# Two gated cross-attention and expert layers: inputs packed per partition, context work first, work moved between VectorE, ScalarE and GpSimd

### Which function is being tuned?

```python
# x, ctx_1024: (32, 128, 256)
x = x + tanh(g_xattn[0]) * retention(layernorm(x), ctx, ctx, Wq, Wk, Wv)
#   q, k = x @ Wq, ctx @ Wk;  rotated: x * cos + rot(x) * sin;  (q k^T * decay) @ (ctx @ Wv)
x = x + tanh(g_ffn[0]) * moe(layernorm(x), Wg, bg, We, be)
#   softmax gate, top 2 of 8, y = sum of gate_e * (x @ We[e]^T + be[e])
x = x + tanh(g_xattn[1]) * attention(ctx, layernorm(x), ctx, Wk, bk, Wq, bq, Wc, bc)
#   16 heads of 16 channels, softmax, output projection
x = x + tanh(g_ffn[1]) * mixed_attention(layernorm(x), Wq, Wk, Wv, ...)
#   pooled = x.mean(tokens); logits = relu(pooled @ Wg1 + bg1) @ Wg2 + bg2; top 2 of 4, softmax
#   W = w1 * W[first] + w2 * W[second] for each of q, k, v; 16-head self-attention; @ Wo + bo
```

### Which lines change?

1. Every input of a core, activations, context, weights and tables, is one DRAM tensor of 128 rows, and each DMA takes a stretch of columns of it. x and the transposed context come two batches at a time, and the small weights come with the masks.
2. The lists of steps and the banks are written anew. The key and value products of the context of all four batches come earlier, and `a_kt`, `a_v` and `c_km` have four buffers in place of two. There are 3 warm-up matmuls in place of 2.
3. The rotation's sums move from GpSimd (two operations per rotation) to VectorE. VectorE now does one product of full width, two of half width and one sum of full width, where it did two products of full width.
4. The normalised x of stages c and d is made by GpSimd in one operation, in place of a small VectorE operation and one on ScalarE.
5. Of the three mixed matrices the one for v is made from two scaled copies by ScalarE and a sum by GpSimd, in place of a scaled copy by ScalarE and a multiply-add by VectorE.
6. `select` goes from GpSimd to ScalarE. The two small products of `c_z2` and `e_z2` on VectorE become one, since the attention product writes its output in another order. The probabilities lie in the memory of the raw expert weights.

```diff
-WARM = 2
+WARM = 3
...
+PACK = {
+    "x": [("x0", D), ("x1", D)],
+    "k": [("wk0", KT * D), ("ctxt0", D), ("ctxt1", D)],
+    "masks": [
...
+    "turn_k": [("turn_k", 3 * P), ("wv0", KT * D)],
+    "k1": [("wk1", KT * D), ("ctxt2", D), ("ctxt3", D)],
+    "q": [("wq0", KT * D), ("turn_q", 3 * P)],
+    "x2": [("x2", D), ("x3", D)],
...
-        warm.0 a_k.0 a_tr.0 a_q.0 a_v.0 a_k.1 a_r.0 a_v.1 a_tr.1 a_o.0 a_q.1 c_k.0 c_k.1 a_k.2 c_k.2 b_tr.0 a_r.1 a_v.2 a_tr.2
-        a_o.1 b_g.0 a_q.2 b_m0.0 a_k.3 a_v.3 b_w.0 b_tr.1 b_m1.0 b_g.1 a_tr.3 b_be.0 a_r.2 a_q.3 b_m2.0 a_o.2 b_m3.0 b_m1.1
...
+        warm.0 a_k.0 a_tr.0 a_k.1 a_v.0 a_q.0 a_tr.1 a_v.1 c_k.0 a_r.0 c_k.1 a_o.0 a_v.2 a_k.2 a_k.3 a_tr.2 a_v.3 b_tr.0 a_q.1
+        b_g.0 a_tr.3 a_q.2 a_r.1 b_m0.0 a_o.1 a_r.2 a_q.3 a_o.2 b_w.0 b_m1.0 b_be.0 a_r.3 b_m2.0 b_tr.1 a_o.3 b_m3.0 b_g.1
...
-        in_x.0 in_masks.0 in_ctxt.0 in_k.0 in_turn_k.0 in_q.0 in_turn_q.0 in_v.0 in_small.0 in_x.1 in_ctxt.1 in_we0.0 in_we1.0
-        in_k1.0 in_x.2 in_ctxt.2 in_we2.0 in_we3.0 in_q1.0 in_rows.0 in_x.3 in_ctxt.3 in_ctx.0 in_mix.0 e_out.0 e_out.1 e_out.2
-        e_out.3
+        in_x.0 in_masks.0 in_k.0 in_turn_k.0 in_q.0 in_k1.0 in_x2.0 in_we0.0 in_we1.0 in_rows.0 in_we2.0 in_we3.0 in_q1.0
+        in_ctx.0 in_mix.0 e_out.0 e_out.1 e_out.2 e_out.3
...
-                if s in ("a_ka", "a_qa"):
-
-                    k = s[2]
-                    tab = {"k": a_ktab, "q": a_qtab}[k]
-                    dst = {"k": a_kt, "q": a_qt}[k][now]
-                    after(pool, f"a_{k}.free", t + 1)
-                    after(pool, "a_r.full", t + 1 - TWO)
-                    nc.gpsimd.tensor_tensor(dst[:, 0], tab[:, 0, 0], tab[:, 1, 1], ALU.subtract)
-                    plus(dst[:, 1], tab[:, 0, 1], tab[:, 1, 0]).then_inc(sem[f"a_{k}t_done"], 1)
+                if s in ("c_nm", "d_nm"):
+
+                    k = s[0]
+                    xn = {"c": c_xn, "d": d_xn}[k]
+                    after(pool, f"{k}_rstd_done", t + 1)
+                    after(pool, f"{k}_tr.full", t)
+                    nc.gpsimd.tensor_scalar(xn[:, :], stream[t], mv[k][now][:, 0:1], rstd[k][now][:, 1:2], ALU.subtract,
+                                            ALU.mult).then_inc(sem[f"{k}_xn_done"], 1)
+                if s == "d_c2s":
+
+                    after(pool, "d_c2", 2 * t + 1)
+                    after(pool, "d_second", t + 1)
+                    plus(d_wx[:, 2], d_wx[:, 2], second[:, :]).then_inc(sem["d_c2"], 1)
...
+                if s == "d_c2b":
+
+                    after(act, "d_shares", 3 * (t + 1))
+                    after(act, "d_c2", 2 * t)
+                    nc.scalar.activation(second[:, :], c["wx"][:, bass.ds(chosen[t][1] * (3 * KT * D) + 2 * KT * D, KT * D)], ACT.Copy,
+                                         scale=top["d"]["r"][now][:, 1:2]).then_inc(sem["d_second"], 1)
...
-                for f in range(2):
-                    ins = nc.vector.tensor_tensor(tab[:, f], tiles(psum(s, t)[:, 0:D]),
-                                                  c[table][:, f * P:(f + 1) * P].unsqueeze(1).broadcast_to([P, KT, P]), ALU.mult)
-                ins.then_inc(sem[f"{s}.free"], 1)
+                nc.vector.tensor_tensor(straight[s[2]][:, :, :], tiles(psum(s, t)[:, 0:D]), cos.unsqueeze(1).broadcast_to([P, KT, P]), ALU.mult)
+                nc.vector.tensor_tensor(crossed[s[2]][:, 0], psum(s, t)[:, P:D], minus_sin, ALU.mult)
+                nc.vector.tensor_tensor(crossed[s[2]][:, 1], psum(s, t)[:, 0:P], sin, ALU.mult).then_inc(sem[f"{s}.free"], 1)
+
+            def summed(s, t, dst, ring_of):
+
+                after(dve, f"{s}.free", t + 1)
+                after(dve, "a_r.full", t + 1 - ring_of)
+                nc.vector.tensor_tensor(dst[:, :, :], straight[s[2]][:, :, :], crossed[s[2]][:, :, :], ALU.add).then_inc(sem[f"{s}t_done"], 1)
```

More of the change, by code:

```diff
@@ L30 @@
 BLK = 32
-WARM = 2
+WARM = 3
+IDLE = 2
 TWO = 2
 BX = 4 * KT
[L36 to L41, removed]
-    ],
+PACK = {
+    "x": [("x0", D), ("x1", D)],
+    "k": [("wk0", KT * D), ("ctxt0", D), ("ctxt1", D)],
+    "masks": [
+        ("ident", P), ("parity", 2), ("pick", GH), ("iota", E0), ("decay", P), ("g", 4), ("bgate", E0), ("bq1", KT), ("bk1", 2 * KT),
+        ("bx", E1 * BX), ("bh", 1), ("wl", E0), ("bl", E0), ("wgate", KT * E0),
+    ],
+    "turn_k": [("turn_k", 3 * P), ("wv0", KT * D)],
+    "k1": [("wk1", KT * D), ("ctxt2", D), ("ctxt3", D)],
+    "q": [("wq0", KT * D), ("turn_q", 3 * P)],
+    "x2": [("x2", D), ("x3", D)],
+    "we0": [("we0", KT * 2 * D)],
+    "we1": [("we1", KT * 2 * D)],
@@ L43 @@
     "rows": [("be", D), ("bc1", D), ("bo", D)],
-    "k1": [("wk1", KT * D)],
+    "we2": [("we2", KT * 2 * D)],
+    "we3": [("we3", KT * 2 * D)],
     "q1": [("wq1", KT * D), ("wc1", KT * D)],
+    "ctx": [("ctx", NB * D)],
     "mix": [("wh", KT * P), ("wx", E1 * 3 * KT * D), ("wo", KT * D)],
 }
[L48 to L53, removed]
@@ L146, in released @@
 def released(product, t):
-    if product == "warm":
+    if product in ("warm", "idle"):
         return "warm_ready", 1
@@ L163, in ring @@
             return [sb(f"{name}_{k}", *shape, dt=dt) for k in range(n)]
-        wsum, tsum = sum(n for _, n in PACKED), sum(n for _, n in SHAPES)
-        w_sb, t_sb = sb("w_sb", wsum), sb("t_sb", tsum)
-        c = {}
[L168 to L172, removed]
+        data = sb("data", sum(n for _, n in PARTS))
+        c, at = {}, 0
+        for name, n in PARTS:
+            c[name] = data[:, at:at + n]
+            at += n
         bk1 = c["bk1"].rearrange("p (o m) -> p o m", o=2)
@@ L179, in build @@
         we_h, we_l = sb("we_h", KT * E0 * D, dt=F32R), sb("we_l", KT * E0 * D, dt=F32R)
-        experts = sb("experts_sb", KT * E0 * D)
-        we_hi, we_lo, we = (w[:, :].rearrange("p (j k n) -> p j k n", j=E0 // 2, k=KT) for w in (we_h, we_l, experts))
+        we_hi, we_lo = (w[:, :].rearrange("p (j k n) -> p j k n", j=E0 // 2, k=KT) for w in (we_h, we_l))
+        we = [c[f"we{j}"].rearrange("p (k n) -> p k n", k=KT) for j in range(E0 // 2)]
         tg = sb("tg", 4)
@@ L187, in build @@
         ones = sb("ones", P)
-        stream, ctx = ring("stream", D, n=NB), sb("ctx_sb", NB, D)
-        ctxt = ring("ctxt", KT, P, n=NB)
+        stream = [c[f"x{t}"] for t in range(NB)]
+        ctx = c["ctx"].rearrange("p (b d) -> p b d", b=NB)
+        ctxt = [c[f"ctxt{t}"].rearrange("p (k q) -> p k q", k=KT) for t in range(NB)]
+        idle = sb("idle", KT * D)
+        eps = sb("eps", 2)
         a_xn, a_t = sb("a_xn", D), ring("a_t", KT, P)
-        a_ktab, a_qtab = sb("a_ktab", 2, KT, P), sb("a_qtab", 2, KT, P)
-        a_kt, a_qt = ring("a_kt", KT, P), ring("a_qt", KT, P)
-        a_v, a_ret = ring("a_v", D), ring("a_ret", P)
+        straight, crossed = ({k: sb(f"{n}_{k}", KT, P) for k in "kq"} for n in ("straight", "crossed"))
+        a_kt, a_qt = ring("a_kt", KT, P, n=NB), ring("a_qt", KT, P)
+        a_v, a_ret = ring("a_v", D, n=NB), ring("a_ret", P)
         b_xn, b_t = sb("b_xn", D), ring("b_t", KT, P)
@@ L209, in build @@
         mv = {s: ring(f"{s}_mv", 2) for s in "abcd"}
-        nmr = {s: ring(f"{s}_nmr", 1) for s in "abcd"}
+        nmr = {s: ring(f"{s}_nmr", 1) for s in "ab"}
         rstd = {s: ring(f"{s}_rstd", 2) for s in "abcd"}
@@ L218, in build @@
         qt = {s: ring(f"{s}_qt", KT, P) for s in "ce"}
-        km = {s: ring(f"{s}_km", KT, 2, P) for s in "ce"}
+        km = {"c": ring("c_km", KT, 2, P, n=NB), "e": ring("e_km", KT, 2, P)}
         vp = {s: ring(f"{s}_vp", H, BLK) for s in "ce"}
@@ L224, in build @@
         mxt = {s: sb(f"{s}_mxt", P, dt=F32R) for s in "ce"}
-        pt = {s: ring(f"{s}_pt", GH, P, n=NG) for s in "ce"}
-        turned_y = {s: sb(f"{s}_ty", GH, NB, BLK) for s in "ce"}
-        rz = {s: sb(f"{s}_rz", GH, NB) for s in "ce"}
-        zy = {s: sb(f"{s}_zy", KT, NB, 2, HD) for s in "ce"}
+        pt = {s: [c[f"we{2 * i + g // 2}"].rearrange("p (n j q) -> p n j q", n=2, j=GH)[:, g % 2] for g in range(NG)] for i, s in enumerate("ce")}
+        turned_y = {s: sb(f"{s}_ty", H, BLK) for s in "ce"}
+        rz = {s: sb(f"{s}_rz", H) for s in "ce"}
+        zy = {s: sb(f"{s}_zy", H, HD) for s in "ce"}
         yt = {s: ring(f"{s}_yt", KT, P) for s in "ce"}
@@ L267, in _ @@
         def _(sp):
-            def load(part, parts, tile, src):
-                at = sum(n for before in list(parts)[:list(parts).index(part)] for _, n in parts[before])
-                end = at + sum(n for _, n in parts[part])
-                sp.dma_start(tile[:, at:end], src[:, at:end]).then_inc(sem[f"loaded_{part}"], 16)
             def step(s, t):
-                if s == "in_x":
-                    sp.dma_start(stream[t][:, :], x[t]).then_inc(sem[f"loaded_x{t}"], 16)
-                elif s == "in_ctxt":
-                    sp.dma_start(ctxt[t][:, :, :], ctxt_in[t]).then_inc(sem[f"loaded_ctxt{t}"], 16)
-                elif s == "in_ctx":
```

(130 more changed lines are left out.)

123 lines of the change are left out of this document (63 added, 60 removed), and 12 rows, old and new, of the table BANK.

### What did one profiled run look like?

The page is one execution under the profiler, slowest core; times in us unless marked ns, Lnnn a source line. Parts: engine busy times, 40 slices in busy tenths (PEclk is TensorE's granted clock), DMA queues, the critical chain, the costliest instruction groups (busy, mean ns, idle before and its releaser), DMA issues.

```text
span 133.7 us, 3623 instructions; the slowest of 8 cores (129.5 to 133.8 us)
## 1 busy us (share of the span) xinstructions
PE 116.5 (87%) x1240; PEld 93.9 (70%) x1240; DVE 97.9 (73%) x321; ACT 71.5 (53%) x182; POOL 44.9 (34%) x85
## 2 busy tenths in 40 slices
PE   5559999999799999999999886999977999999631
PEld 2038989879668786867879666798775888778410
DVE  2022464684997999999784898678998989899351
ACT  3020549936000644220859545588966999864620
POOL 5560499889775254000143606003020000001200
PEclk9985699999999999999999999589999999999997
DMA  3799999998200000000000000000000000001111
GB/s 96 184 238 315 348 296 280 401 327 314 88 0 0 0 7 0 2 0 5 0 5 0 0 0 5 5 2 0 2 0 0 5 7 0 5 0 44 39 39 39
DMA packets 4433, 10.37 MB, mean 78 GB/s; under 512 B 576, under 2 KB 3008, under 8 KB 4288
## 3 DMA queue, kind: packets, MB, share of 16 engines
q1 hardware_dynamic: 4416, 10.15, 24.5%
HBM read 9.62 MB, written 0.52 MB: 76 GB/s over the span
## 4 chain that ended last, share of the span: by engine, by line
PE 41%; issue 22%; DVE 21%; POOL 6%; ACT 6%; DVEq 1%; ACTq 0%; POOLq 0%
PE bank L790 28%; PE bank L831 4%; DVE stream L677 4%; DVE e_smx L684 3%; PE bank L822 3%; PE bank L843 3%; DVE c_smx L684 3%; POOL sel L325 2%; DVE d_wx L783 2%; PE bank L795 1%; POOL d_rstd L336 1%; ACT c_km L402 1%; PE bank L961 1%; ACT a_xn L431 1%; ACT we_h L375 1%
## 5 line engine op out<-in xcount | busy, mean ns | idle before, releaser
L677 DVE SCALAR_TENSOR_TENSOR stream<-bank,b_wt,stream 128x256 f32<-128x256 f32 x32 | 15.3, 479 | 1.7 <-PE bank L790 1.1
L388 ACT ACTIVATE c_pt<-bank 128x512 f32<-128x512 f32 x16 | 8.4, 603 | 8.0 <-PE bank L834 8.0
L790 PE MATMUL bank<-we_h,b_th 128*128 128x512 f32 x32 | 11.5, 441 | 0.0
L300 POOL TENSOR_TENSOR e_xb<-stream,gbo 128x256 f32<-128x256 f32 x4 | 2.9, 728 | 25.2 <-DVE e_out L530 25.2
L790 PEld LDWEIGHTS bank<-ctxt,w_sb 128*128 128x128 f32 x64 | 8.7, 209 | 3.5 <-DMA w_sb<-weights 3.2
L684 DVE TENSOR_REDUCE c_smx<-bank 128x4 f32<-128x512 f32 x16 | 10.1, 681 | 1.0 <-PE bank L822 1.0
L684 DVE TENSOR_REDUCE e_smx<-bank 128x4 f32<-128x512 f32 x16 | 10.3, 677 | 0.0
L790 PE MATMUL bank<-ctxt,w_sb 128*128 128x128 f32 x64 | 8.9, 295 | 1.6 <-DMA w_sb<-weights 1.6
L790 PE MATMUL bank<-we_h,b_tl 128*128 128x512 f32 x32 | 10.1, 395 | 0.0
L790 PE MATMUL bank<-we_l,b_th 128*128 128x512 f32 x32 | 10.0, 395 | 0.0
L388 ACT ACTIVATE e_pt<-bank 128x512 f32<-128x512 f32 x16 | 8.3, 609 | 2.7 <-PE bank L834 2.7
(11 more groups left out here) (165 smaller groups left out, 303.4 us busy)
## 6 DMA issues: line engine op xcount, KB each, us to landing
w_sb<-weights SPq DMA_DIRECT2D x1, 3456.0 KB, 23.3
experts_sb<-experts SPq DMA_DIRECT2D x4, 512.0 KB, 8.7
w_sb<-weights SPq DMA_DIRECT2D x4, 256.0 KB, 5.6
stream<-x SPq DMA_DIRECT2D x4, 128.0 KB, 7.3
ctxt<-ctxt SPq DMA_DIRECT2D x4, 128.0 KB, 6.8
w_sb<-weights SPq DMA_DIRECT2D x1, 512.0 KB, 12.4
ctx_sb<-ctx SPq DMA_DIRECT2D x1, 512.0 KB, 13.7
out<-e_out SPq DMA_DIRECT2D x4, 128.0 KB, 1.7
```

The source lines that it names most:

```text
L300: return nc.gpsimd.tensor_tensor(dst, a, b, ALU.add)
L388: nc.scalar.activation(pt[s][g][:, :, :], tiles(psum(f"{s}_u{g}", t)), ACT.Exp).then_inc(sem[f"{s}_u.free"], 1)
L677: nc.vector.scalar_tensor_tensor(stream[t][:, :], psum(s[:4], t)[:, i * D:(i + 1) * D], b_wt[now][:, e:e + 1], stream[t][:, :], ALU.mult, ...
L790: return nc.tensor.matmul(dst, lhs, rhs, start=k == 0, stop=k == last)
```

### How fast was the old version?

| | before |
|---|---|
| time, median of 3 runs | 136.28 us (135.61 to 137.9) |
| the profiled execution: its time, its span | 135.61 us, 133.7 us |
| TensorE matmul busy (PE) | 116.5 us, 87% |
| VectorE busy (DVE) | 97.9 us, 73% |
| ScalarE busy (ACT) | 71.5 us, 53% |
| GpSimd busy (POOL) | 44.9 us, 34% |
| DMA | 4433 packets, 10.37 MB; 576 under 512 B, 3008 under 2 KB |
| chain that ended last | PE 41%, issue 22%, DVE 21%, POOL 6%, ACT 6% |

### What was expected?

TensorE was taken to bound most of the kernel, busy for 116.5 of 133.7 us. From 136.3 us, 1.2 (start), 0.3 (rotation) and 1.5 (stages c to e) came off, giving 133.3 us, range 129.8 to 137.0.

### What happened to the run time?

Run time went up by 3.7%.

The change made the kernel slower: 1.037 times the time of the kernel before, 95% interval 1.030 to 1.044. Five of its 13 executions took 140.96 to 141.49 us (median 141.27), and the kernel before took 135.33 to 137.9 us, median 137.26 of 13, beside them. In the other 8 some cores of the changed kernel had a clock near 0.8 and the time was 147.8 to 152.2 us; the ratio leaves these out, as it does the longer executions of the kernel before, and so it lies above 1.029, which is 141.27 over 137.26.

A forecast was written before the change was run, and what follows sets the result against it.

The forecast's parts named there:

- the rotation on VectorE: Rotation sums moved from GpSimd: about 0.6 us more VectorE work for each of eight, 5 us in all; 0.3 us won.
- The start: First 10 us: longer lines and context products in front let TensorE work sooner, winning 1.2 of 4.5 us idle.
- The late stages: Stages c to e: VectorE loses four multiply-adds, 3.0 us, and some small operations; about half should show, 1.5 us.
- Costs nothing: Stages c and d: GpSimd's normalisation, near 0.86 us, replaces two operations and a hand-over at no cost.
- The way to the other side: GpSimd's v sums take 1.7 us, rotation delays experts 1 to 2 us, start wins nothing: about 140 us; slower had 0.16.

### Why was the prediction wrong?

The forecast was 133.3 us, 3 us faster, from 129.8 to 137.0 us, with 0.50 for faster by over 2%. The kernel took 141.27 us, 1.037 times the kernel before.

**The main cause.** The change moves the sums of the rotation to VectorE with both operands in SBUF, the main memory on the core, into the stretch where GpSimd forms the low halves of the expert weights (`we_l`) in instructions of 2.4 us. Three of the eight sums waited for the end of such an instruction and took 2.17, 2.21 and 1.72 us in place of 0.42 us. TensorE stood still for 5.1 us, and the span grew by 5.4 us. With one operand of the sum in PSUM, where TensorE had written its product, and nothing else changed, all eight took 0.424 us and the kernel 0.995 times the time of before (0.989 to 1.000). With GpSimd's instruction cut into quarters the longest sum took 0.88 us and the kernel 137.3 and 139.1 us, beside 138.1 us for the kernel before. The Trainium skill, on its page "SBUF — State Buffer", section "Who interferes with whom", states it as a rule: a VectorE instruction with two SBUF inputs contends with a GpSimd instruction that reads SBUF, and the lock they contend for is exclusive. By that rule the sums would be held exactly where they were; the traces agree, with an end 0.27 us behind GpSimd's.

**The step that failed: the rotation on VectorE costs "5 us in all, in a stretch where it is half idle", and moving it wins 0.3 us.** The cost of the operations was near the truth where nothing held them: a product of 0.41 us, two of 0.28 and a sum of 0.42, in all 1.26 us with their overlap where the two products of before took 0.76, so 0.5 us more for each of eight against the forecast's 0.6. But the step added up operation times of VectorE alone, as if an engine's price for an operation did not depend on what its neighbour does, and it took idle time as room. Half idle was also read from 10 to 20 us alone (4.55 us busy); from 20 to 40 us, where all three long sums came to lie, VectorE of the kernel before was busy for 14.85 of 20 us and GpSimd for 17.18. The 4.8 us that the three sums took beyond their length came on top. The profile before had a sign: a cast of 128 x 2 elements had a mean of 705 ns among neighbours of 150, since one of the four met `we_l` and took 2.13 us.

**The start, "1.2 us of the 4.5 us idle": not won.** The first real product started at 6.4 to 7.5 us on the eight cores before and at 8.2 to 9.3 us after. It waited for the transfer in which its weights now come with two batches' context. Longer lines cut the packets from 4433 to 2753, but from 10 to 20 us the rate was 319 GB/s against 313. From 10 to 20 us the profiled core had a clock of 1.00, where it had been 0.69, but the other seven cores had 0.84 to 0.90, within the 0.70 to 1.00 of the other seven before; so nothing is shown of what the third warm-up product is worth. With the sum in PSUM the last high product of the experts, where the loss of the changed kernel is complete, started at 65.9 to 67.2 us on the eight cores, against 65.1 to 65.9 on six cores before (61.6 and 61.9 on the other two). Even without the held sums the early part is no faster.

**The late stages, "about half should show, 1.5 us": 1.2 us came, and the slowest core lost it again at a lower clock.** From that last high product to the end of the span six cores of the kernel before, with a granted clock of 0.96 there, needed 67.7 to 67.9 us; its other two, at 0.99, needed 66.4 and 66.6. Six cores of the changed kernel at 0.95 or 0.96 needed 66.5 to 66.7 us. The slowest core, which sets the time, had 0.91 there and needed 67.8 us, no less than before; with the sum in PSUM three cores at 0.90 or 0.91, the slowest among them, needed 67.7 or 67.8 and the other five 66.3 to 66.8. So this term was nearly right in size, and the path it left out was the clock. "Costs nothing", said of GpSimd's normalisation of x (`d_xn`), was not quite so: it was priced at 0.86 us and took 1.23, and TensorE once waited 1.6 us for it. Which of the late moves gave the 1.2 us stays open, since both trials that put late work back were spoilt by the order of the lists.

**The way to the other side, "about 140 us".** This was the forecast's own rival. Its time was near by luck, for its reason was another. It had GpSimd's sum of 512 columns at 1.7 us (measured 1.27 to 1.83) and a delay of 1 to 2 us from more VectorE work. What came was a stop of 5 us from an operation that the forecast had at 0.42 us.

### What carries over to other kernels?

Before an element-wise operation with two SBUF operands moves to VectorE, look at what GpSimd does in that stretch and how long one of its instructions is: that length, and not the busy share, is what a meeting can cost. Keep one operand in PSUM where it comes from there anyway, or cut the long GpSimd instruction. In a profile, a group whose mean is far above its shortest member is a sign that something holds it; ask for its longest one and what ran beside it. And before a stage is called unchanged, compare it on cores that had the same clock in it: here the slowest cores hid a gain of 1.2 us.

### What did the runs show of the hardware?

A tiny operation with a single tensor operand can be held as well. In the kernel with the sum in PSUM, `b_w`, 128 x 8 from SBUF with two scalars, took 1.39 us beside a running `we_l` and ended with it, while operations of 128 x 1 right before it took their usual 0.14 to 0.28 us (timeline, VectorE, then GpSimd):

```profile
26.93 0.14 DVE L587 TENSOR_SCALAR b_s<-b_e 128x1 f32<-128x1 f32 x1
...
27.30 0.28 DVE L598 TENSOR_SCALAR b_r<-b_r,b_e,tg 128x1 f32<-128x1 f32 x1
...
27.73 1.39 DVE L606 TENSOR_SCALAR b_w<-data,b_if,b_sg 128x8 f32<-128x8 f32 x1
```

```profile
24.41 4.69 POOL L298 TENSOR_TENSOR we_l<-data,we_h 128x1024 fp32r<-128x1024 f32 x2
```

GpSimd seems to be held too. In the changed kernel three of its operations began while a long sum was still running: `b_tl` took 0.92 us, the second `we_l` of the pair 2.52 and `c_vp` 1.03. In the kernel with the sum in PSUM `b_tl` took 0.73 us beside the short sums and `c_vp` 0.87, and a `we_l` that meets no long sum takes 2.34 to 2.39.
